# Local attention: one computation of the scores, with the probabilities turned by TensorE and copied by ScalarE and VectorE

**Trace summary.** How to read it: one execution, slowest core, us unless ns; L and a number is a source line. 1 busy time by engine, 2 the same in 40 slices (tenths; PEclk the granted TensorE clock), 3 DMA queues, 4 the chain that set the end, 5 groups by cost and what they waited for, 6 DMA issues and landing times.

```text
span 1312.3 us, 17245 instructions
## 1 busy us (share of the span) xinstructions
PE 1045.0 (80%) x6500; PEld 619.3 (47%) x6500; DVE 765.8 (58%) x1569; ACT 545.9 (42%) x1060; POOL 228.1 (17%) x248
## 2 busy tenths in 40 slices
PE   3877878866996888885799688777679878788788
PEld 3444646544342564653444356554434336556332
DVE  3646374365765737446585564745467564663566
ACT  3363454433443455433254436433325344634222
POOL 3013041220001305022000321312100041322100
PEclk9598989885997998987699799898779989998889
DMA  9020000001121000000012000000101200000021
GB/s 244 21 34 1 1 0 1 1 0 35 50 54 36 1 1 0 1 1 20 23 50 53 28 1 0 2 0 0 35 24 51 42 8 1 0 1 1 0 83 56
DMA packets 60866, 31.68 MB, mean 24 GB/s; under 512 B 38189, under 2 KB 51184, under 8 KB 60784
## 3 DMA queue, kind: packets, MB, share of 16 engines
q1 hardware_dynamic: 59684, 30.42, 8.6%
q10 hardware_dynamic: 972, 0.16, 0.1%
q0 software_dynamic: 128, 0.01, 0.0%
HBM read 28.02 MB, written 2.36 MB: 23 GB/s over the span
## 4 chain that ended last, share of the span: by engine, by line
PE 62%; DVE 24%; ACT 8%; issue 4%; DMA 1%; ACTq 0%; POOL 0%; DVEq 0%; SPq 0%
PE bank L843 5%; PE bank L1113 4%; PE bank L941 4%; PE bank L1106 4%; PE bank L1117 3%; PE bank L1012 3%; PE bank L901 3%; PE bank L927 3%; PE bank L766 2%; PE bank L972 2%; PE bank L631 2%; PE bank L723 2%; PE bank L942 2%; PE bank L751 2%; DVE mx L1721 2%
## 5 line engine op out<-in xcount | busy, mean ns | idle before, releaser
L573 POOL TENSOR_TENSOR arena<-arena,rot 128x256 f32<-128x256 f32 x64 | 51.0, 797 | 611.7 <-ACT arena L1309 611.7
L843 PE MATMUL bank<-w_qkv,hT 128*128 128x512 f32 x192 | 104.0, 688 | 24.4 <-DVE hT L1618 21.8
L1912 DVE SCALAR_TENSOR_TENSOR arena<-bank,vcol,wb 128x512 f32<-128x512 f32 x64 | 48.1, 751 | 87.2 <-ACT arena L1434 59.8
L1261 ACT ACTIVATE PT<-bank 128x512 f32<-128x512 f32 x128 | 69.5, 595 | 64.6 <-PE bank L751 64.3
L1592 DVE TENSOR_REDUCE mx<-bank 128x2 f32<-128x512 f32 x128 | 81.9, 684 | 13.4 <-PE bank L723 13.3
L1434 ACT ACTIVATE arena<-bank,vhalf 128x512 f32<-128x512 f32 (+1 forms) x68 | 46.7, 687 | 101.7 <-PE bank L1106 101.6
L1113 PE MATMUL bank<-nT,w_u 128*128 128x512 f32 x128 | 75.4, 673 | 4.5 <-DVE arena L1926 4.5
L1721 DVE TENSOR_REDUCE mx<-bank 128x2 f32<-128x384 f32 (+1 forms) x96 | 53.3, 597 | 41.7 <-PE bank L901 41.7
L1309 ACT ACTIVATE arena<-bank 128x512 f32<-128x512 f32 x64 | 37.9, 593 | 94.1 <-PE bank L843 94.0
L843 PEld LDWEIGHTS bank<-w_qkv,hT 128*128 128x128 f32 x192 | 40.8, 222 | 74.8 <-issue 54.8
L1366 ACT ACTIVATE PT<-bank 128x320 f32<-128x320 f32 x128 | 48.8, 433 | 64.9 <-PE bank L927 64.9
(11 more groups left out here) (229 smaller groups left out, 2226.1 us busy)
## 6 DMA issues: line engine op xcount, KB each, us to landing
wb<-w_dram SPq DMA_DIRECT2D x128, 128.0 KB, 2.9
w_qkv<-in_L_ffn_wqkv SPq DMA_DIRECT2D x2, 768.0 KB
x_tok<-in_x SPq DMA_DIRECT2D x4, 256.0 KB, 3.1
c_tok<-in_ctx SPq DMA_DIRECT2D x4, 256.0 KB, 3.8
order_dram<-att SPq DMA_DIRECT2D x16, 64.0 KB, 4.1
x_tok<-order_dram SPq DMA_DIRECT2D x8, 128.0 KB, 2.1
out<-o_out SPq DMA_DIRECT2D x4, 256.0 KB, 2.3
w<-in_L_ffn_w SPq DMA_DIRECT2D x2, 341.0 KB
```

Of the source, the lines that this page charges most:

```text
L573: nc.gpsimd.tensor_tensor(qk_s[:, m, :, 0:h2], qk[:, m, :, h2:LD], tab[:, :, 0:h2].to_broadcast([128, LH, h2]), ALU.mult)
L843: mm(bank[proj[n % 6]][:, :], hT[:, :, :].rearrange("p b n -> p (b n)")[:, 128 * t:128 * t + 128], w_qkv[:, l, INNER * part:INNER * part + ...
L1261: A(PT[:, n % 4, :, :].rearrange("p a b -> p (a b)"), bank[5 + n % 2][:, :], ACT.Exp, scale=float(DH) ** -0.5).then_inc(s_a_exp, 1)
```

**Old kernel.**

- measured time, median of 3 (lowest, highest): 1315.09 us (1313.0 to 1315.59)
- profiled execution: its time, its span: 1314.08 us, 1312.3 us
- busy: PE, PEld, DVE, ACT, POOL: 1045.0, 619.3, 765.8, 545.9, 228.1 us
- chain that ended last: PE 62%, DVE 24%, ACT 8%, issue 4%
- mean granted TensorE clock: 0.894
- second scores, PE: L916, L921, L927: 28.1, 20.0, 49.0 us
- value product, PE: L941, L942: 65.4, 48.9 us
- turning back, PE: L955: 25.3 us
- first scores, PE: L896, L901: 28.7, 52.5 us
- row maxima, DVE: L1721, x96: 53.3 us
- splitting them, DVE: L1561, L1563, L1565, L1567, x16 each: 3.1, 3.1, 3.1, 6.5 us
- exponentials L1366 and copies L1334, ACT: 48.8, 37.9 us

**Computes.**

```python
q, k, v = (to_heads(t) for t in jnp.split(h @ wqkv, 3, axis=-1))
q, k = l2norm(q) * qs, l2norm(k) * ksc
q, k = rotary_xpos(q, k)
# local_attention: each window of 64 sees itself and the window before
sim = jnp.einsum('bhwid,bhwjd->bhwij', bq * 8.0, bk)
mask = (i < j) | (i > j + WINDOW) | (j == -1)
attn = jax.nn.softmax(jnp.where(mask, -max, sim), axis=-1)
out = jnp.einsum('bhwij,bhwjd->bhwid', attn, bv)
x = x + out @ wo          # then a gated feed-forward
```

**Change tried.** The scores are computed once, with queries on the partitions. The maximum of each head, times the inverse norm of q, becomes a bias per partition of ScalarE's exponential, and the inverse norm of q its scale, so that only k is scaled by VectorE. The factor 8 moves into the table of rotations for k. Each exponential covers one head of one tile. TensorE turns the probabilities (three 128x128 blocks a head), ScalarE copies the turned blocks of even heads, VectorE those of odd heads, and the value product then has queries on its partitions, ready to be divided. Banks are dealt out anew, and parts of the three lists of instructions change places. The diff, cut to its core (of long removed stretches only the first line is kept):

```diff
--- before.py
+++ after.py
...
+        mring = (0, 1, 4, 5, 0, 1)
+        lunits = [(0, 0, 4, 0), (0, 0, 4, 1), (1, 0, 2, 0), (1, 0, 2, 1), (1, 2, 2, 0), (1, 2, 2, 1)]
+        exps_after = (4, 8, 10, 12, 14, 16)
+        tbank = (6, 7, 4, 5)
...
+        probs_first = PT[:, 0:2].rearrange("p a b n -> p (a b n)").rearrange("p (h k) -> p h k", h=LH)
+        probs_second = PT[:, 2:4].rearrange("p a b n -> p (a b n)").rearrange("p (h k) -> p h k", h=LH // 2)
+        ptx = sb("ptx", [128, 2, 384])
+        probs_T = [oraw[:, :, :].rearrange("p r n -> p (r n)")[:, 384 * n:384 * n + 384] for n in range(2)] \
+            + [ptx[:, n, :] for n in range(2)]
...
                         def turned(m):
-                            pe.wait_ge(s_l_scaled, of(s_l_scaled, l * 2 * T + m + 1))
+                            if m % 2:
+                                pe.wait_ge(s_l_scaled, of(s_l_scaled, l * T + m // 2 + 1))
+                            else:
+                                pe.wait_ge(s_l_rotated, of(s_l_rotated, l * 2 * T + m + 1))
+                            if m in (4, 6):
+                                pe.wait_ge(s_l_probs_out, of(s_l_probs_out, l * NB * LH // 2 + 3))
+                                pe.wait_ge(s_l_probs_out_odd, of(s_l_probs_out_odd, l * NB * LH // 2 + 3))
+                            if m in (5, 7):
+                                pe.wait_ge(s_l_probs_out, of(s_l_probs_out, l * NB * LH // 2 + 4))
+                                pe.wait_ge(s_l_probs_out_odd, of(s_l_probs_out_odd, l * NB * LH // 2 + 4))
                             if m < 3:
...
-                        def scores_for_max(bb):
...
+                        def scores_B(bb, n):
+                            t, p0, per, _ = lunits[n]
+                            w, q0 = 128 + WIN * t, N * bb + 128 * t
+                            pe.wait_ge(s_l_turned_out, of(s_l_turned_out, l * 2 * T + 4 * bb + 2 * t + 2))
+                            if n >= 4:
+                                pe.wait_ge(s_l_exp, of(s_l_exp, l * 2 * NB * LH + 16 * bb + exps_after[n - 3]))
+                            elif bb:
+                                pe.wait_ge(s_l_exp, of(s_l_exp, l * 2 * NB * LH + 16))
+                                if n >= 2:
+                                    pe.wait_ge(s_l_probs_out, of(s_l_probs_out, l * NB * LH // 2 + LH // 2))
+                                    pe.wait_ge(s_l_probs_out_odd, of(s_l_probs_out_odd, l * NB * LH // 2 + LH // 2))
+                            o = [bank[mring[n + e]] for e in range(2)]
                             for e in range(2):
-                                mm(o[e][:, 0:320], identb, cb[:, K_MK:K_MK + 320], start=True, stop=False, skip_group_check=True)
...
+                                mm(o[e][:, 0:w * per], identb, cb[:, K_MQ + WIN * (1 - t):K_MQ + 192]
+                                   .unsqueeze(1).to_broadcast([128, per, w]), start=True, stop=False, skip_group_check=True)
+                            for j in range(per):
                                 for e in range(2):
                                     r = slice(64 * e, 64 * e + 64)
-                                    last = mm(o[e][:, 192 * kt:192 * kt + w], lkT[r, p, k0:k0 + 128], lq[r, p, k0:k0 + w],
-                                              start=False, stop=kt == 1, skip_group_check=True)
-                                    if kt == 1:
-                                        last.then_inc(s_l_scores_less_max, 1)
+                                    last = mm(o[e][:, w * j:w * j + w], lq[r, p0 + j, q0:q0 + 128],
+                                              lkT[r, p0 + j, q0 - WIN * t:q0 + 128],
+                                              start=False, stop=j == per - 1, skip_group_check=True)
+                                    if j == per - 1:
+                                        last.then_inc(s_l_scores, 1)
+                        def probs_turned(g):
+                            bb, p = g // (LH // 2), g % (LH // 2)
+                            pe.wait_ge(s_l_exp, of(s_l_exp, l * 2 * NB * LH + 16 * bb + (12 if p < 2 else 16)))
+                            if p == 0 and bb == 0:
+                                pe.wait_ge(s_l_projection_out, of(s_l_projection_out, (l + 1) * 3 * T - 1))
+                            if p == 0 and bb == 1:
+                                pe.wait_ge(s_l_heads_out, of(s_l_heads_out, l * T + TPB))
+                            if p >= 2:
+                                pe.wait_ge(s_l_probs_out, of(s_l_probs_out, l * NB * LH // 2 + g - 1))
+                                pe.wait_ge(s_l_probs_out_odd, of(s_l_probs_out_odd, l * NB * LH // 2 + g - 1))
+                            for e in range(2):
+                                h, o = 2 * p + e, bank[tbank[(2 * p + e) % 4]]
+                                tr(o[:, 0:128], probs_first[:, h, :], ident)
+                                for c in range(2):
+                                    last = tr(o[:, 128 + 128 * c:256 + 128 * c],
+                                              probs_second[:, h % 4, 128 * c:128 * c + 128], ident)
+                                last.then_inc(s_l_probs_turned, 1)
                         def value_B(g):
                             bb, p = g // (LH // 2), g % (LH // 2)
-                            pe.wait_ge(s_l_exp, of(s_l_exp, l * NB * LH + 2 * g + 2))
+                            pe.wait_ge(s_l_probs_out, of(s_l_probs_out, l * NB * LH // 2 + g + 1))
+                            pe.wait_ge(s_l_probs_out_odd, of(s_l_probs_out_odd, l * NB * LH // 2 + g + 1))
                             if g >= 2:
-                                pe.wait_ge(s_l_values_out, of(s_l_values_out, l * NB * LH // 2 + g - 1))
+                                pe.wait_ge(s_l_normalised, of(s_l_normalised, l * NB * LH // 2 + g - 1))
                             for e in range(2):
-                                o, h = bank[g % 2][0:LD + 1, N * e:N * e + N], 2 * p + e
...
+                                h, P = 2 * p + e, probs_T[(2 * p + e) % 4]
+                                o = [bank[2 + g % 2][:, (LD + 1) * k:(LD + 1) * k + LD + 1] for k in (e, 2 + e)]
+                                mm(o[0], P[:, 0:128], lv[:, TPB * bb, h, :], start=True, stop=True)
+                                mm(o[1], P[:, 256:384], lv[:, TPB * bb + 1, h, :], start=True, stop=False,
+                                   skip_group_check=True)
+                                last = mm(o[1], P[64:128, 128:256], lv[64:128, TPB * bb, h, :], start=False, stop=True,
+                                          skip_group_check=True)
                             last.then_inc(s_l_values, 1)
-
...
...
                         groups = NB * LH // 2
                         for bb in range(NB):
-                            for m in ((0, 1, 2, 3), (6, 7))[bb]:
-                                turned(m)
-                            scores_for_max(bb)
-
+                            g0 = LH // 2 * bb
+                            if bb == 0:
+                                turned(0)
+                                turned(1)
+                            scores_B(bb, 0)
+                            turned(4 * bb + 2)
+                            turned(4 * bb + 3)
+                            scores_B(bb, 2)
                             if bb == 0:
                                 project(l, T - 1)
                             else:
                                 o_turned(0)
                                 o_turned(1)
-                            max_transposed(T + NB * l + bb, range(TPB * bb, TPB * bb + TPB), 4)
-                            pe.wait_ge(s_max_out, of(s_max_out, T + NB * l + bb + 1))
+                            scores_B(bb, 4)
+                            probs_turned(g0)
+                            probs_turned(g0 + 1)
+                            value_B(g0)
                             if bb == 1:
                                 output(0)
-                            g0, g1 = LH // 2 * bb, LH // 2 * (bb + 1)
...
+                            probs_turned(g0 + 2)
+                            value_B(g0 + 1)
+                            if bb == 1:
+                                centre_pe(hflat, 0, 0, s_shifted, 2 * NB * l + NB + 1)
+                            probs_turned(g0 + 3)
+                            if bb == 0:
+                                turned(4)
+                            value_B(g0 + 2)
+                            if bb == 1:
+                                var_pe(2 + l, 0, 0)
+                            value_B(g0 + 3)
+                            if bb == 0:
+                                turned(5)
...
+                        def exp_B(bb, n):
+                            t, p0, per, e = lunits[n]
+                            w = 128 + WIN * t
+                            act.wait_ge(s_l_max_scaled, of(s_l_max_scaled, l * NSB + len(lunits) * bb + n + 1))
+                            if bb and n == 0:
```

(152 more changed lines are left out.)

52 lines of the change are left out of this document (4 added, 48 removed).

**Forecast.** TensorE was taken to set the pace of local attention before the change, VectorE to limit first halves after it. Savings in both halves, together 9 us a layer, times 8, gave 72 us: 1243 us predicted, range 1212 to 1278.

**Effect.** Change in run time: +1.7%.

The changed kernel takes 1335.01 us (median of four runs, 1334.27 to 1340.64), the kernel before 1314.18 us. The ratio is 1.0167, with a 95% interval of 1.0137 to 1.0198: 20.8 us slower, where 72 us faster was forecast.

A forecast was written before the change was run, and what follows sets the result against it.

The forecast's parts named there:

- TensorE loses about 160 us of work: TensorE: 237 us of second scores and wide products give way to 384 turns and 384 narrow products, about 75 us.
- ScalarE stays level: ScalarE: two small exponentials at 0.3 us each replace one of 433 ns, and a shorter copy replaces the old one.
- The second half falls from 21 to about 16 us: A layer's second half, first scores to last division: no maxima round trip or second scores; turn, copy, product partly overlap.
- The first half gains 4 us, with VectorE the limit: A layer's first half: VectorE work about 21 us against 24, plus an earlier start of the scores; 4 us taken.
- The named way to the other side: Serial chain from maximum to product, VectorE inside rotations: over 1 us more a half layer, 1330 us; chance of slower 0.04.

**Why the prediction was wrong.**

**The main cause of the slower time is TensorE's clock.** The change makes TensorE wait, for VectorE's last copies of turned probabilities at the end of a layer's first half and for ScalarE's exponentials and copies in the second, and the granted clock falls to its lower level (1.2 of 2.4 GHz). In a second half that had run at 1.00 throughout, 14 us now run at 0.54; the scores there take 3.10 us and not 1.75, and TensorE is busy for 1.25 us of the four behind them. The mean granted clock fell from 0.894 to 0.860. With idle products put into TensorE's waits and nothing else changed, the clock was 0.893 again and the kernel took 1315.8 us, not 1335.0: 19.2 of the 20.8 us. The Trainium skill, in "TensorE: Matmul & The Clock Gate", section "HAM oscillation — how this bites in real kernels", describes waits for DMA that bring every next burst of products in at the throttled clock; the trace agrees for the burst, with 3.10 against 1.75 us for the same score products, but the waits here are for ScalarE and VectorE. Which wait tips the clock is not shown: in the six us before the second half TensorE was busy for 4.98 us, and the clock fell; with idle products for 5.86 us, and it stayed; but in the kernel before for 4.99 us, and it stayed too.

**That leaves why so little was gained at level clock**, that is with the mean clock of the kernel before, where 72 us had been forecast. With idle products the kernel took 1315.8 us against 1314.5 of before in the same comparison; 9.5 us of idle products stand in its chain, so without them it is an estimated 1306 us, a gain of 8 and not of 72. The prediction's steps, one by one:

*"TensorE loses about 160 us of work": wrong, and the step on which the gain rested.* It put 384 turns and 384 narrow products at 0.1 us each, 75 us, in place of 237. The turns held: a pair of heads takes 0.65 us in the chain below. The products did not. Each is float32 in two instructions, with 128 columns of probabilities loaded as weights for only 65 columns of values. The changed kernel's chain over one pair (start us, us, what):

```profile
478.23 0.11 PE bank L935
...
478.88 0.17 PE bank L951 x2
479.05 0.22 PE bank L952 x2
479.28 0.36 PE bank L954 x2
479.64 0.37 PE bank L951 x2
480.00 0.22 PE bank L952 x2
480.23 0.36 PE bank L954 x2
480.59 0.63 PE bank L634 x2
```

Turning and products take 2.36 us (478.23 to 480.59), the products alone 1.71. The same piece of the kernel before:

```profile
445.09 0.27 PE bank L916 x2
445.36 0.24 PE bank L921 x4
445.61 0.60 PE bank L927 x8
446.21 0.47 PE bank L941 x2
446.68 0.22 PE bank L942 x2
446.89 0.33 PE bank L941 x2
447.22 0.22 PE bank L942 x2
447.44 0.24 PE bank L955 x4
447.68 0.27 PE bank L916 x2
```

Second scores, wide products and turning back took 2.59 us (445.09 to 447.68). So the change saves 0.23 us a pair, 15 us over the 64 pairs, where 160 were counted. Both terms were off: 2.59 us a pair is 166 us and not 237, and 2.36 us a pair is 151 us and not 75. The 237 is a sum of the busy times of lines whose products overlap; counted once where they overlap, these lines are busy for 177 us, and the turns and narrow products of the changed kernel for 175. At level clock TensorE's busy time without the idle products is 1059.3 - 24.7 = 1034.6 us, 10 below the 1045.0 of before. With the products made bf16, and idle products kept, the kernel took 1297.6 us and not 1315.8: the dear products were on the path.

*"ScalarE stays level": wrong.* Small exponentials had been put at 0.3 us, which for 256 of them is already 77 us against the 48.8 of before. They stand 0.36 us (128 columns) and 0.43 us (192) apart, because scale and bias are read per partition: with constants the 256 took 58.0 us of ScalarE and not 100.5, and the kernel 1324.3 us and not 1335.0, at the same mean clock (0.861 against 0.860). The Trainium skill, "ScalarE: Activation LUTs", section "What ACT_TABLE_LOAD costs", gives about 93 ns for each such operand; the trace agrees nearly, with 0.17 us measured for two.

*"The second half falls from 21 to about 16 us": wrong in sign, and the term of the forecast that missed by most.* Measured to the next stage's first product it went from 22.4 to 27.2 us a layer, and to 24.8 at level clock. What had been removed was a round trip of the maxima, 1.75 us (537.91 to 539.66 in the kernel before); in its place the chain passes ScalarE for eight exponentials (2.90 us), two copies of turned tiles queued behind them (0.98), four exponentials (1.7) and two more copies (0.98) before the first turn. At level clock the first turn of probabilities comes 11.6 us after the first scores; before, the first product of the second scores came after 9.2 us, with 2 us of output products ahead of it that now stand behind the first turns. From there to the next stage it takes 13.2 us in both kernels, so turning and narrow products gained nothing either. The forecast added the engines' loads; it did not put ScalarE's list in order against TensorE's.

*"The first half gains 4 us, with VectorE the limit": half right.* The scores do start 3.3 us a layer earlier (149.2 to 122.6 us over eight). The half itself got longer by 1.3 us a layer, so 2.0 of the 4 us came. With idle products it is 1.0 us longer, and 1.2 us of idle products stand in its chain. VectorE is in the chain near the half's end, with rotations and its copies in turn. It also waited behind a scaling that ScalarE's late inverse norms release; with those norms moved ahead the kernel took 1332.9 us, 2 us less.

*The named way to the other side*, a serial chain served by a VectorE that stands inside rotations, which adds over 1 us a half layer and ends at 1330 us, came near the measured 1335 us, but partly by luck. A serial chain did add time: with idle products the halves together got 3.4 us longer a layer, 1.2 of it the idle products themselves. But 2.4 us of that are in the second half, where ScalarE's list holds the chain up and VectorE has no rotations left, and the way lacked the clock, without which the kernel is level with the one before. The 0.07 left for any outcome but faster was far too low.

What stays open: how the level-clock loss of the halves divides between exponentials and value products. Cheap exponentials gave 10.8 us at the changed kernel's low clock. At level clock that was not measured: with idle products and cheap exponentials together the executions went from 1301.6 to 1326.4 us as the clock went from 0.883 to 0.859. With one wide exponential per bank in place of two or four the clock fell to 0.851 and the kernel took 1337.4 us, so that total does not say what the exponentials alone cost.

**What to carry to other kernels.**

Price a product from the chain of a like product, both its weight columns and its moving columns and the two instructions of float32: a swap of operands that saves a turn back can cost as much as it saves. Do not add up the busy times of lines whose products overlap; take the length of the piece in the chain. When work is taken from TensorE and a wait put in its place, read the granted clock of that stretch, and expect the products after the wait to take nearly twice as long; a few idle products in the wait test that cheaply, but look whether they stand in the chain themselves. For a chain through a second engine, write down what stands ahead of each piece in that engine's list, not only what the pieces cost.

**What the runs showed of the hardware.**

- 96 idle products of 24.7 us together made the kernel 19.2 us faster, though 9.5 us of them stood in the chain; a stretch that had a granted clock of 0.54 had 1.00 with them.
- Per-partition scale and bias cost ScalarE 0.17 us an exponential, more than the 64 further columns of the wider form (0.07 us).
- Less work for TensorE can come with less clock: with bf16 products the mean clock fell from 0.893 to 0.853 while the kernel became 18.3 us faster.
- An exponential of 128x512 written in a strided order of heads, with scale and bias per partition, took 0.78 us; the plain 128x512 form (L1266) takes 0.595 us. The runs do not say whether the stride or the two operands made the difference.
